# Attention keys and values kept in place between query blocks, with key loads split from query loads

## The edit

Before, each iteration loads all the keys and values that its queries see (blocks 0 to c) to the start of its buffer. For keys the places of a buffer are now chosen as they were for values: with c = 0 or 1, groups 0 and 1 use the first half of a buffer and groups 2 and 3 the second half. An iteration with c = 1 then loads only block 1 of the keys and values, and one with c = 2 and g = 0 or 1 only block 2; what was loaded for the same group before stays in place. All else is loaded whole. The load of an iteration's keys is separated from that of its queries. It waits for the iteration that last read the places that it writes, not always for the one two before, and for the stored keys only. In blocks 4 and 5 it may be issued at an earlier step. The semaphores on which TensorE waits for keys and queries are six, not two.

The steps at which keys are issued, worked out from the code:

| iteration | 16 | 17 | 18 | 19 | 20 | 21 | 22 | 23 |
|---|---|---|---|---|---|---|---|---|
| before | 125 | 140 | 143 | 146 | 149 | 152 | 159 | 166 |
| after | 125 | 140 | 132 | 146 | 137 | 149 | 144 | 152 |

Queries stay at the steps of before. For one block of keys an iteration moves 512 KB, for one block of values 256 KB, and for its queries 512 KB.

```diff
--- before.py
+++ after.py
@@ -228,26 +228,50 @@
            max(H2_AT) + 2: (N_BLK - 2, N_BLK - 1)}
 SLOTS_W = 5
 GATES_AT = 9
-KEYS_AT = {max(LAST[it - 2] - PE_LEAD, 0): it for it in range(2, len(ITERS))}
+QUERIES_AT = {max(LAST[it - 2] - PE_LEAD, 0): it for it in range(2, len(ITERS))}
+N_SETS = 6
+
+
+def home(it):
+
+    i, g = ITERS[it]
+    return NBLK // 2 * (g // 2) if BLOCKS[i][1] < NBLK // 2 else 0
+
+
+def fresh(it):
+
+    i, g = ITERS[it]
+    c = BLOCKS[i][1]
+    return c if c < NBLK // 2 or c == NBLK // 2 and g < 2 else 0
+
+
+def read_places(it):
+
+    return set((it % 2, home(it) + c) for c in range(BLOCKS[ITERS[it][0]][1] + 1))
+
+
+def written_places(it):
+
+    return set((it % 2, home(it) + c) for c in range(fresh(it), BLOCKS[ITERS[it][0]][1] + 1))
+
+
+PLACE_FREE = {it: max([before for before in range(it) if read_places(before) & written_places(it)], default=-1)
+              for it in range(len(ITERS))}
+KEYS_AT = {}
+for it in range(2, len(ITERS)):
+    i, g = ITERS[it]
+    step = max(LAST[it - 2] - PE_LEAD, 0)
+    if i >= NBLK and BLOCKS[i][1] < NBLK // 2:
+        stored = max(s for s in STORE_AT if (i, "Q3") in STORE_AT[s])
+        ahead = LAST[PLACE_FREE[it]] + (3 if it % 2 else 1) + 3 * (g // 2) + 3 * BLOCKS[i][1]
+        step = min(step, max(ahead, stored + 3, LAST[it - N_SETS] - PE_LEAD + 1))
+    KEYS_AT.setdefault(step, []).append(it)
 BIAS_AT = {LAST[it - 2] - PE_LEAD + 1: it for it in range(2, len(ITERS))}
 
 
-def values_row(it):
-
-    i, g = ITERS[it]
-    return T // P // 2 * (g // 2) if BLOCKS[i][1] < NBLK // 2 else 0
-
-
-def values_used(it):
-
-    return set((it % 2, row) for row in range(values_row(it), values_row(it) + (BLOCKS[ITERS[it][0]][1] + 1) * TPB))
-
-
-VALUES_FREE = {it: max([before for before in range(it) if values_used(before) & values_used(it)], default=-1)
-               for it in range(len(ITERS))}
 VALUES_AT = {}
 for it in range(2, len(ITERS)):
-    VALUES_AT.setdefault(max(LAST[VALUES_FREE[it]] + 1 if VALUES_FREE[it] >= 0 else 0, LAST[it - 3] + 1 if it > 2 else 0),
+    VALUES_AT.setdefault(max(LAST[PLACE_FREE[it]] + 1 if PLACE_FREE[it] >= 0 else 0, LAST[it - 3] + 1 if it > 2 else 0),
                          []).append(it)
 CODES_AT = {LAST[i * NG - 2] - PE_LEAD - 1: i for i in range(1, N_BLK)}
 
@@ -587,7 +611,7 @@
         dve_chain, pool_chain = sem("dve_chain"), sem("pool_chain")
         st_qk = [sem(f"st_qk{m}") for m in range(4)]
         st_w, st_s, st_l, st_g, st_v = sem("st_w"), sem("st_s"), sem("st_l"), sem("st_g"), sem("st_v")
-        keys_in = [sem(f"keys_in{p}") for p in range(2)]
+        keys_in = [sem(f"keys_in{p}") for p in range(N_SETS)]
         bias_in = [sem(f"bias_in{p}") for p in range(2)]
         values_in = [sem(f"values_in{p}") for p in range(4)]
         codes_in = sem("codes_in")
@@ -707,22 +731,36 @@
             def load_keys(it):
                 i, g = ITERS[it]
                 c, p = BLOCKS[i][1], it % 2
+                done = max(PLACE_FREE[it], it - N_SETS)
+                if done >= 0:
+                    sp.wait_ge(raw_mm, LAST[done] + 1)
+                for m in (2, 3):
+                    sp.wait_ge(st_qk[m], 16 * N_QK * (i + 1))
+                new = slice(fresh(it) * BLK, (c + 1) * BLK)
+                place = slice((home(it) + fresh(it)) * BLK, (home(it) + c + 1) * BLK)
+                k_both = heads("k_split", 2 * HD, i, g, new).rearrange("(j z r) t -> z r j t", z=2, r=2 * HD)
+                k_rows = heads("k_split", 2 * HD, i, g, new).rearrange("(j z s r) t -> z s r j t", z=2, s=2, r=HD)
+                load = lambda dst, src: sp.dma_start(dst.bitcast(F32), src).then_inc(keys_in[it % N_SETS], 16)
+                for z in range(2):
+                    row = z * ROWS
+                    load(k_st[row:row + 2 * HD, p, :, place], k_both[z])
+                    load(k_st[row + 2 * HD:row + 3 * HD, p, :, place], k_rows[z, 1])
+                    load(k_st[row + 3 * HD:row + 4 * HD, p, :, place], k_rows[z, 0])
+
+            def load_queries(it):
+                i, g = ITERS[it]
+                c, p = BLOCKS[i][1], it % 2
                 if it >= 2:
                     sp.wait_ge(raw_mm, LAST[it - 2] + 1)
-                for m in range(4):
+                for m in (0, 1):
                     sp.wait_ge(st_qk[m], 16 * N_QK * (i + 1))
-                seen, own = slice(0, (c + 1) * BLK), slice(c * BLK, (c + 1) * BLK)
-                k_both = heads("k_split", 2 * HD, i, g, seen).rearrange("(j z r) t -> z r j t", z=2, r=2 * HD)
-                k_rows = heads("k_split", 2 * HD, i, g, seen).rearrange("(j z s r) t -> z s r j t", z=2, s=2, r=HD)
+                own = slice(c * BLK, (c + 1) * BLK)
                 q_rows = heads("q_split", 2 * HD, i, g, own).rearrange("(j z r) t -> z r j t", z=2, r=2 * HD)
-                load = lambda dst, src: sp.dma_start(dst.bitcast(F32), src).then_inc(keys_in[p], 16)
                 for z in range(2):
-                    row = z * ROWS
-                    load(k_st[row:row + 2 * HD, p, :, seen], k_both[z])
-                    load(k_st[row + 2 * HD:row + 3 * HD, p, :, seen], k_rows[z, 1])
-                    load(k_st[row + 3 * HD:row + 4 * HD, p, :, seen], k_rows[z, 0])
                     for half in range(2):
-                        load(q_mv[row + half * 2 * HD:row + (half + 1) * 2 * HD, p, :, :], q_rows[z])
+                        row = z * ROWS + half * 2 * HD
+                        sp.dma_start(q_mv[row:row + 2 * HD, p, :, :].bitcast(F32), q_rows[z]
+                                     ).then_inc(keys_in[it % N_SETS], 16)
 
             def load_bias(it):
                 i, g = ITERS[it]
@@ -747,12 +785,12 @@
             def load_values(it):
                 i, g = ITERS[it]
                 b, c = BLOCKS[i]
-                if VALUES_FREE[it] >= 0:
-                    sp.wait_ge(pv_mm, LAST[VALUES_FREE[it]] + 1)
+                if PLACE_FREE[it] >= 0:
+                    sp.wait_ge(pv_mm, LAST[PLACE_FREE[it]] + 1)
                 sp.wait_ge(st_v, 16 * N_V * (i + 1))
-                first = values_row(it)
-                sp.dma_start(v_sb[:, it % 2, first:first + (c + 1) * TPB, :],
-                             dram["v_rows"][b * T:b * T + (c + 1) * BLK, g * (HG * VW):(g + 1) * (HG * VW)
+                first, end = home(it) + fresh(it), home(it) + c + 1
+                sp.dma_start(v_sb[:, it % 2, first * TPB:end * TPB, :],
+                             dram["v_rows"][b * T + fresh(it) * BLK:b * T + (c + 1) * BLK, g * (HG * VW):(g + 1) * (HG * VW)
                                             ].rearrange("(n p) v -> p n v", p=P)).then_inc(values_in[it % 4], 16)
 
             def load_codes(i):
@@ -839,6 +877,7 @@
             for o in ("Q0", "Q1", "C", "L"):
                 store(0, o)
             load_keys(0)
+            load_queries(0)
             store(0, "V1")
             sp.wait_ge(pad_ready, 1)
             load_codes(0)
@@ -847,6 +886,7 @@
             load_values(0)
             load_rows(2)
             load_keys(1)
+            load_queries(1)
             load_bias(1)
             load_values(1)
             for s in range(NSTEP):
@@ -854,8 +894,10 @@
                     load_values(it)
                 if s in CODES_AT:
                     load_codes(CODES_AT[s])
-                if s in KEYS_AT:
-                    load_keys(KEYS_AT[s])
+                for it in KEYS_AT.get(s, []):
+                    load_keys(it)
+                if s in QUERIES_AT:
+                    load_queries(QUERIES_AT[s])
                 if s in BIAS_AT:
                     load_bias(BIAS_AT[s])
                 if s == 0:
@@ -1114,14 +1156,14 @@
                 it, pieces = STEPS[s]
                 p = it % 2
                 if s == FIRST[it]:
-                    pe.wait_ge(keys_in[p], 16 * N_KEYS * (it // 2 + 1))
+                    pe.wait_ge(keys_in[it % N_SETS], 16 * N_KEYS * (it // N_SETS + 1))
                 if s:
                     pe.wait_ge(tanh_ready, s)
                 for kt, column, query, width in pieces:
                     for hd in range(HG):
                         row = hd % 2 * ROWS
                         mm = pe.matmul(raw_ps[:, hd, column:column + width],
-                                       k_st[row:row + ROWS, p, hd // 2, kt * P:(kt + 1) * P],
+                                       k_st[row:row + ROWS, p, hd // 2, home(it) * BLK + kt * P:home(it) * BLK + (kt + 1) * P],
                                        q_mv[row:row + ROWS, p, hd // 2, query:query + width], start=True, stop=True)
                 mm.then_inc(raw_mm, 1)
 
@@ -1158,7 +1200,7 @@
                 for kt, column, query, width in pieces:
                     for hd in range(HG):
                         mm = pe.matmul(o_ps[hd * VW:(hd + 1) * VW, query:query + width],
-                                       v_sb[:, p, values_row(it) + kt, hd * VW:(hd + 1) * VW],
```

(1 more changed line is left out.)

## The computation

```python
x: (2, 2048, 256); 16 heads of 16 numbers; c: (2, 256)
h = layernorm(x) * (1 + ca) + sa
q, k, v = split(h @ qkv_w.T)                      # per head
scores = sips_alpha * tanh(q @ k.T / sips_beta)
scores += lam * (soft_bits @ soft_bits.T) / 2     # soft_bits = tanh(h @ hex_w.T)
scores += (hexc @ Mh @ hexc.T) / 6 * scale        # hexc = tanh(h @ q6_w.T), Mh per head
attn = softmax(where(causal, scores, -inf))
x = x + ga * ((attn @ v) @ out_w.T)
h = layernorm(x) * (1 + cb) + sb
x = x + gb * top2_of_8_experts(h)                 # silu(h @ w1[e] + b1[e]) @ w2[e] + b2[e]
```

## The kernel as it stood

| | |
|---|---|
| median of 3 runs | 1864.66 us (1861.12 to 1866.59) |
| profiled execution, its time | 1864.55 us |
| profiled execution, its span | 1862.8 us |
| mean granted TensorE clock | 0.959 |
| TensorE matmuls busy | 1731.7 us (93%) |
| VectorE busy | 1308.7 us (70%) |
| ScalarE busy | 1231.8 us (66%) |
| GpSimd busy | 620.1 us (33%) |
| moved by DMA | 288.49 MB, mean 155 GB/s |

### One profiled run, no edit

How to read it: one execution, slowest core, us unless ns; L and a number is a source line. 1 busy time by engine, 2 the same in 40 slices (tenths; PEclk the granted TensorE clock), 3 DMA queues, 4 the chain that set the end, 5 groups by cost and what they waited for, 6 DMA issues and landing times. The chain is left out here.

```text
span 1862.8 us, 35368 instructions
## 1 busy us (share of the span) xinstructions
PE 1731.7 (93%) x11140; PEld 1041.6 (56%) x11141; DVE 1308.7 (70%) x2675; ACT 1231.8 (66%) x1260; POOL 620.1 (33%) x715
## 2 busy tenths in 40 slices
PE   4788999999999989999999999899469999999997
PEld 1333434334334334334433334488369999999997
DVE  6457878878888877887877878544636666666664
ACT  1167999999999978989999999633413333333332
POOL 0645341532532552342240201246612222222222
PEclk8778999999999999999999999899779999999998
DMA  4589795667763298966674480272257777777773
GB/s 165 165 210 186 179 184 127 151 131 157 166 119 108 68 185 194 179 132 150 132 163 100 97 196 18 62 228 91 92 191 202 197 200 197 201 198 200 196 202 75
DMA packets 183562, 288.49 MB, mean 155 GB/s; under 512 B 20832, under 2 KB 114144, under 8 KB 181280
## 3 DMA queue, kind: packets, MB, share of 16 engines
q1 hardware_dynamic: 168096, 264.92, 56.7%
q0 software_dynamic: 13440, 17.97, 5.7%
q10 hardware_dynamic: 1920, 4.23, 0.6%
HBM read 218.09 MB, written 68.96 MB: 154 GB/s over the span
## 5 line engine op out<-in xcount | busy, mean ns | idle before, releaser
L1299 DVE SCALAR_TENSOR_TENSOR probs<-probs,scal,bil_ps 128x512 f32<-128x512 f32 (+1 forms) x1152 | 789.1, 714 | 234.1 <-PE bil_ps L1141 182.0
L1220 ACT ACTIVATE probs<-probs 128x2048 f32<-128x2048 f32 (+1 forms) x288 | 522.5, 1814 | 68.0 <-DVE probs L1299 67.3
L1213 ACT ACTIVATE probs<-raw_ps 128x2048 f32<-128x2048 f32 (+1 forms) x288 | 509.2, 1768 | 39.4 <-PE raw_ps L1123 30.9
L1141 PE MATMUL bil_ps<-u_mv,w_st 50*128 50x512 f32 (+3 forms) x1280 | 466.8, 451 | 27.3 <-DVE probs L1299 14.0
L1141 PEld LDWEIGHTS bil_ps<-u_mv,w_st 50*128 50x128 f32 x1280 | 199.1, 186 | 504.8 <-DVE probs L1299 416.8
L2021 ACT ACTIVATE rows_sb<-fc_ps,b 128x128 f32<-128x128 f32 x576 | 161.0, 369 | 345.5 <-DVE hid_lo L2053 304.4
L1160 PE MATMUL o_ps<-probs,v_sb 128*32 128x512 f32 (+3 forms) x2560 | 296.2, 544 | 0.1
L1123 PE MATMUL raw_ps<-q_mv,k_st 64*128 64x512 f32 (+3 forms) x1280 | 270.6, 395 | 11.9 <-ACT probs L1213 7.9
L1977 PE MATMUL fc_ps<-modrow,rows_sb 128*128 128x128 f32 x2304 | 271.4, 277 | 0.0
L1977 PEld LDWEIGHTS fc_ps<-modrow,rows_sb 128*128 128x128 f32 x2304 | 265.3, 193 | 0.0
L1950 POOL DMA_INDIRECT out<-modrow,token x72 | 125.4, 1742 | 379.3 <-DVE modrow L2086 362.4
(11 more groups left out here) (233 smaller groups left out, 1566.1 us busy)
## 6 DMA issues: line engine op xcount, KB each, us to landing
rows_sb<-in_w SPq DMA_DIRECT2D x72, 1024.0 KB, 4.9
q_mv<-q_split SPq DMA_DIRECT2D x128, 128.0 KB, 8.9
k_st<-k_split SPq DMA_DIRECT2D x48, 256.0 KB, 8.9
rows<-x_rows SPq DMA_DIRECT2D x72, 130.0 KB, 2.1
v_rows<-rows_sb SPq DMA_DIRECT2D x8, 1024.0 KB, 8.1
o_t<-o_sb SPq DMA_DIRECT2D x32, 256.0 KB, 8.5
k_st<-k_split SPq DMA_DIRECT2D x16, 512.0 KB, 8.7
v_sb<-v_rows SPq DMA_DIRECT2D x8, 1024.0 KB, 14.3
```

Source lines behind the costliest of these rows:

```text
L1141: mm = pe.matmul(bil_ps[:, hd % 2, column:column + width], codes(kt)[row:row + BIAS_ROWS, :], u_mv[row:row + BIAS_ROWS, p, hd // 2, query: ...
L1213: act.activation(probs[:, s % NBUF, :, first:BLK], raw_ps[:, :, first:BLK], ACT.Tanh).then_inc(tanh_ready, 1)
L1220: act.activation(scores, scores, ACT.Exp).then_inc(exp_ready, 1)
L1299: dve.scalar_tensor_tensor(scores, scores, scal[:, ALPHA:ALPHA + 1], bil_ps[:, hd % 2, first:BLK], ALU.mult, ALU.add).then_inc(sum_ready, 1)
```

## On the chip

Change in run time: -0.34%.

Over 20 runs of each kernel the change took the median from 1865.26 us (1859.31 to 1874.13) to 1860.47 us (1854.32 to 1865.63). The ratio of the times is 0.9966, with a 95% interval of 0.9955 to 0.9978: faster by 0.34%, or 6.3 us of 1865 (4.1 to 8.4 us). The ratio is not the quotient of the two medians, which lie 4.8 us apart; that too is within its interval.

A forecast was written before the change was run, and what follows sets the result against it. TensorE was taken to set the pace, transfers only near 150 and 690 us. Gains of 4.3 us (150), 5.7 us (690) and 2.0 us (clock) sum to 12 us, giving 1852.5 us, range 1844 to 1861 us.

The forecast's parts named there:

- its 2 us for the clock: After the pauses near 150 and 690 us: shorter pauses spare the clock, 2 us counted of 4.3 us lost.
- the rest of the attention: Attention away from 150 and 690 us: TensorE busy without a break, transfers cost nothing, some 12 MB less off the path.
- The waits near 690 us: Before iteration 20: TensorE's waits of 1.1 and 4.6 us for queries and bias rows go, all 5.7 us counted.
- the early issue of the keys: Iteration 20's halved keys move about a dozen steps ahead, to DMA share 0.18; part of the 5.7 us counted.
- The waits near 150 us: Before iteration 4: 512 KB of keys and 256 KB of values less at 178 GB/s save 4.3 of 5.3 us waited.
- 2.1 us of bias wait near 134 us: Ahead of the iteration 4 waits near 150 us: the other bias wait, 2.1 us, comes before them and stays.
- The way to the other side: One queue in program order: an early key load holds back queries and bias rows, 5.7 us or more, near 1867 us.

## Afterwards

### Why the prediction had the direction right and the size wrong

The forecast was 1852.5 us, 12 us less than 1864.66. Measured is a ratio of 0.9966, 6.3 us less (4.1 to 8.4), with a median of 1860.47 us. The main cause of what was gained is the second batch (blocks 4 to 7), at the entry to block 5. With its loads alone changed the kernel had a ratio of 0.9954 (0.9935 to 0.9973) to the kernel before, 8.6 us less, while with the loads of the first batch (blocks 0 to 3) alone changed it had 1.0014 (0.9996 to 1.0031).

Two steps of the forecast failed. It counted some 5.3 us at the entry to block 1, near 150 us (4.3 us and half of its 2 us for the clock), where the traces give 2.2 us. And it put the rest of the attention at nothing, where the traces give a loss of 6.1 us to the clock. That second miss is the larger one. Times of steps below run from the start of one step's tanh on ScalarE to that of another's, one profiled execution of each kernel.

**The waits near 690 us.** The forecast counted all 5.7 us of TensorE's waits for queries and bias rows (inputs of the additive terms) of iteration 20, the first of block 5, and with half of its 2 us for the clock that is 6.7 us. That held, and was small. The waits are gone in all four traces that have the second batch changed. Steps 149 to 157, around the entry to block 5, take 27.69 to 29.05 us there and 35.84 to 39.50 us in the four that have not: means of 28.36 and 37.00 us, 8.6 us apart. The forecast's 6.7 us were some 2 us too few. Beyond the waits there is the clock: from 690 to 700 us it was 0.74 before and is 1.00 now. The reason given was half wrong. The forecast named the early issue of the keys beside the smaller load; with all keys issued at the steps of before and the smaller loads kept the ratio was 0.9967 (0.9949 to 0.9985) and the waits were gone all the same. The early issue wasn't needed; the smaller load is the likely reason, though whole loads with keys and queries split were not run.

**The waits near 150 us: the first step that failed.** The forecast took the 4.3 us of transfers that iteration 4, the first of block 1, no longer makes (768 KB at 178 GB/s) for 4.3 us of time (4.4 us with KB of 1024 bytes), and with them the other half of the 2 us for the clock. The transfers did go: the waits for queries and bias rows of iteration 4, 2.1 and 3.2 us, are gone from the trace. But VectorE had 4.5 us of other work, four instructions that compute the gates of both batches once, and in the kernel before they ran while TensorE waited for the bias rows. Without that wait they stand in front of VectorE's sums, and TensorE waits 2.94 us for those sums. So about the 2.1 us of the wait for queries were won and no more: where the three traces with the loads of before took 31.69, 32.47 and 33.24 us for steps 10 to 16, the three with fewer loads took 30.17 to 30.31, which is 2.2 us gained, not 5. The clock gave nothing back, and it doesn't fall after these waits, as the forecast had it: it falls between 144 and 146 us in both kernels, ahead of the long waits, and stays at half for 13.7 us in both. That the gate work takes most of the rest is shown by moving it. With it spread over later steps of the kernel after, those steps took 25.40 us, the low clock there lasted 6.8 us, and the ratio was 0.9939 (0.9917 to 0.9960), 11 us less than before. The same move with the loads of before leaves them at 31.29 us and makes the kernel slower, 1.0031 (1.0013 to 1.0050). So either is worth little without the other. Part of the 11 us, 2.5 us in steps 28 to 45, goes with one dip of the clock there in place of two, and whether the moved gate work brings that is not shown. The forecast read who ended TensorE's wait last and did not look at what VectorE did in the meantime.

**The rest of the attention: the second step that failed, and the larger.** The forecast said that transfers elsewhere cost nothing, as TensorE is busy without a break there, and counted no term for it. No gain showed there, as said, but steps 28 to 45 became 6.1 us longer, and the waits didn't grow to show for it. The granted clock falls to half (1.2 of 2.4 GHz) twice for 6.8 us, near 214 and 269 us, and the mean clock from 205 to 285 us is 0.91 and not 1.00. All three traces with the first batch's loads changed and nothing else moved have both dips (68.62 to 68.71 us); all three with its loads as before have none (62.57 to 62.59). The two with the gate work spread have one each (65.92 and 66.17), one of them with the loads of before, so the loads alone don't decide it. In the forecast the parts were 6.7, 5.3 and 0 us. In the traces they are 8.6 + 2.2 - 6.1 = 4.7 us, within the 4.1 to 8.4 us of the ratio; and for the first batch 2.2 - 6.1 is 3.9 us slower, within its interval of 0.7 us faster to 5.8 us slower. The sum leaves out the steps ahead of 10 and those from 157 to 195, where the two traces of the kernel before differ from each other as much as from the kernel after (144.23 and 146.93 us from 157 to 195, and 146.76 us after).

What brings the dips isn't settled. Both begin at a wait of TensorE for VectorE of 0.54 and 0.55 us. The kernel before has the same two waits (0.55 us each) at full clock, so the wait alone doesn't decide it. From 160 to 205 us TensorE was busy for 44.37 of 45 us in the kernel after and 44.54 in the kernel before, so a pause in the stretch ahead isn't what sets them apart either; the DMA share was 0.48 against 0.77. The Trainium skill (TensorE: Matmul & The Clock Gate, Part 1: The HAM clock gate) has the clock halve when TensorE idles and return when it is busy. The stretch near 690 us agrees, with the clock at 0.74 around a pause of 4.6 us and at 1.00 without it. The dips at 214 and 269 us do not bear it out, and for them the measurement decides: the clock fell with TensorE 98% busy and its longest pause 0.55 us. Nor does the fall near 145 us in the kernel after, where the longest pause since 120 us was 0.66 us.

**A wait that was only in one trace.** The forecast had 2.1 us of bias wait near 134 us stay. It is in none of the seven later traces, the second of the kernel before among them. Such a wait of one trace is no term of a sum, nor is a head start of 6 us at the first step that goes with whether the clock was low for 20.5 or 6.8 us after 60 us (the first step at 94.0 and 94.5 us in the two traces with the long spell, at 88.3 to 90.2 us in the six with the short one). The same page and section of the Trainium skill says that the number of slow matmuls at the start of one kernel differs from run to run. What differed here was a spell 60 us into the kernel, 20.5 and 6.8 us in the two traces of the kernel before.

**The way to the other side.** The forecast feared that an early key load, waiting for the stored keys of block 5, would hold back what stands behind it in SyncE's order. That did not come. In no trace with the early issue is a wait for queries or bias rows left near 690 us.

### What to carry to other kernels

A wait that is taken away uncovers what ran behind it: before a DMA wait is counted as gain, read the timelines of the other engines over the same microseconds and subtract what stands in program order before the next instruction that TensorE needs. Size each place of a change by the time between two marked steps, not by the waits alone, and take a second trace of the kernel before for anything that stands on a single wait. Where a buffer keeps what the next pass reads again, the fewer bytes pay at the entry to the longer blocks, where DMA engines are full, and may pay nothing where they are not. Where TensorE sets the pace the granted clock does too: compare it by stretch, as here it took back 6.1 us that no wait would have told.

### What the runs showed of the hardware

- The granted clock halved for 6.8 us twice in a stretch where TensorE was 98% busy (78.06 of 80 us), with no pause over 0.55 us; each such dip cost about 3 us of the steps. Pauses of the same length at the same places, in the kernel before, brought no dip. Both dips are in three of three traces with the first batch's loads changed and the gate work in its place, and in none of three with its loads as before; the two traces with the gate work spread have one each.
- Near 150 us the clock fell between 144 and 146 us in the traces of both kernels, ahead of the long waits, and was low for 13.7 us in both; in the one trace with the wait for VectorE gone it was low for 6.8 us.
- The length of the low clock after 60 us differed within one kernel, 20.5 and 6.8 us in two traces of the kernel before. The 6 us by which the first step came earlier with the shorter one were gone by step 9. Those stretches have waits for loads that had not landed: 7.2 to 10.2 us for bias rows and 3.6 to 5.9 us for queries in the six traces with the spell of 6.8 us.
